# Relation attention: six batches in flight, its relation bias on GpSimd, its scores and values in tiles of TensorE

**Trace summary.** How to read it: one execution, slowest core, us unless ns; L and a number is a source line. 1 busy time by engine, 2 the same in 40 slices (tenths; PEclk the granted TensorE clock), 3 DMA queues, 4 the chain that set the end, 5 groups by cost and what they waited for, 6 DMA issues and landing times. The chain is left out here.

```text
span 2090.8 us, 28373 instructions
## 1 busy us (share of the span) xinstructions
PE 1637.3 (78%) x9448; PEld 1171.6 (56%) x9448; DVE 990.8 (47%) x2734; ACT 763.7 (37%) x2281; POOL 416.5 (20%) x381
## 2 busy tenths in 40 slices
PE   5438744889457777674889888888879999999997
PEld 3327634777345555553455555555556667777664
DVE  5624440111178888883476766666741312111142
ACT  3213310111046565563365656665652111111110
POOL 0001322000300000000243434343433320001500
PEclk7658767999767776675699998989978999999998
DMA  2134436676400000001776666666647002551100
GB/s 59 44 104 128 123 104 222 225 263 214 137 5 14 9 9 9 9 9 44 209 206 175 194 179 195 184 182 182 194 152 200 24 33 75 159 157 45 47 18 18
DMA packets 188873, 238.09 MB, mean 114 GB/s; under 512 B 30130, under 2 KB 176050, under 8 KB 188268
## 3 DMA queue, kind: packets, MB, share of 16 engines
q1 hardware_dynamic: 179820, 226.56, 35.9%
q0 software_dynamic: 8960, 10.35, 1.8%
HBM read 170.02 MB, written 69.82 MB: 115 GB/s over the span
## 5 line engine op out<-in xcount | busy, mean ns | idle before, releaser
L1404 POOL TENSOR_TENSOR f_sc<-f_sc,f_mask 112x1500 f32<-112x1500 f32 x64 | 198.9, 3107 | 325.4 <-DVE f_sc L1673 325.4
L1582 ACT ACTIVATE f_sc<-f_sc,f_nmax 112x375 f32<-112x375 f32 x256 | 154.0, 603 | 43.9 <-DVE f_nmax L1681 43.9
L1489 PEld LDWEIGHTS ps<-f_ident,f_sc 112*125 112x125 f32 x768 | 104.2, 207 | 89.5 <-issue 73.3
L2168 DVE TENSOR_TENSOR g_h<-ps,g_sil 128x448 f32<-128x448 f32 x64 | 40.0, 625 | 205.4 <-ACT g_sil L2041 205.4
L1453 PE MATMUL ps<-f_pe,f_qr 32*112 32x375 f32 x512 | 107.4, 602 | 37.6 <-DVE f_sc L1673 33.4
L1489 PE MATMUL ps<-f_ident,f_sc 112*125 112x112 f32 x768 | 127.9, 307 | 9.5 <-ACT f_pt L1575 7.0
L1111 ACT ACTIVATE d_sc<-d_sc,d_nmax 112x112 f32<-112x112 f32 x256 | 95.3, 373 | 107.0 <-DVE d_nmax L1238 107.0
L2041 ACT ACTIVATE g_sil<-ps 128x448 f32<-128x448 f32 x64 | 34.8, 544 | 248.6 <-PE ps L1936 248.6
L1673 DVE TENSOR_TENSOR f_sc<-ps,f_rel_in 112x750 f32<-112x750 f32 x128 | 114.0, 930 | 19.1 <-PE ps L1436 18.8
L1681 DVE CUSTOM_DVE_ANT_0 f_sc<-f_sc,ps 112x375 f32<-112x375 f32 x256 | 122.8, 536 | 0.0
L1575 ACT ACTIVATE f_pt<-ps 125x448 f32<-125x448 f32 x192 | 96.4, 534 | 69.4 <-PE ps L1489 69.2
(11 more groups left out here) (362 smaller groups left out, 3239.4 us busy)
## 6 DMA issues: line engine op xcount, KB each, us to landing
c_w<-in_L_ffn_W SPq DMA_DIRECT2D x42, 1024.0 KB
rel<-f_rel_out SPq DMA_DIRECT2D x64, 658.0 KB, 4.3
f_rel_in<-rel SPq DMA_DIRECT2D x64, 656.2 KB, 6.1
g_rg<-in_L_ffn_rg SPq DMA_DIRECT2D x8, 1024.0 KB, 11.5
g_ru<-in_L_ffn_ru SPq DMA_DIRECT2D x8, 1024.0 KB, 12.6
g_rd<-in_L_ffn_rd SPq DMA_DIRECT2D x8, 1024.0 KB, 10.8
b_ct<-in_ctx_T SPq DMA_DIRECT2D x16, 375.0 KB
b_cr<-in_ctx SPq DMA_DIRECT2D x16, 375.0 KB
```

Of the source, the lines that this page charges most:

```text
L1404: nc.gpsimd.tensor_tensor(part, part, mask[:, n % 2, :].unsqueeze(1).broadcast_to([S, 4, C]), ALU.mult).then_inc(s["mul"], 1)
L1489: mm = nc.tensor.transpose(ps[0:CP, t, r * S:(r + 1) * S], sc[:, 4 * g + r, c * CP:(c + 1) * CP], ident[:, :])
L1582: op = nc.scalar.activation(sc[:, h, :], sc[:, h, :], ACT.Exp, bias=nmax[:, h:h + 1], scale=-1.0, accum_out=rsum[:, b % 2, head:head + 1])
```

**Starting point.**

| what | us |
|---|---|
| median of the runs | 2095.09 |
| the profiled execution | 2092.51 |
| its span in the trace | 2090.8 |
| busy in 240 us of the stage (680 to 920): VectorE | 200.74 |
| the same: TensorE matmul | 170.78 |
| the same: ScalarE | 145.86 |
| the same: GpSimd | 10.95 |
| granted TensorE clock there, share of full | 0.72 |

**Reference program.**

```python
q = (x @ Wq.T + bq).reshape(b, s, h, hd)
k = (x @ Wk.T + bk).reshape(b, s, h, hd)
v = (x @ Wv.T + bv).reshape(b, s, h, hd)
attn_scores = jnp.einsum('bihd,bjhd->bhij', q, k) / scale
li = x @ rel_W[:, :d].T
lj = x @ rel_W[:, d:].T
logits = li[:, :, None, :] + lj[:, None, :, :] + rel_b
relation_probs = jax.nn.softmax(logits, axis=-1)
bias = jnp.einsum('bijk,hk->bhij', relation_probs, logical_bias)
gate = jax.nn.sigmoid(x @ gate_W.T + gate_b)
gate = jnp.transpose(gate, (0, 2, 1))[..., None]
attn_scores = attn_scores + gate * bias
attn_weights = jax.nn.softmax(attn_scores, axis=-1)
out = jnp.einsum('bhij,bjhd->bihd', attn_weights, v).reshape(b, s, d)
return out @ Wo.T + bo
```

**Modification.** Relation attention is written out without a loop on the chip, with work on batches n+3 to n-2 in step n. The bias is two products and a sum on GpSimd, in four rounds of four heads each; its offset goes to the shift of the exponential. The scores are sixteen matmuls on 32 rows each, four row tiles of TensorE, with queries that ScalarE masks to the even or odd head. The values go to four column tiles, straight in the turned layout, and the reciprocal sums are spread by GpSimd, turned on TensorE and multiplied in. Gathered rows are waited for one by one.

```diff
-    U = 2
+    ROW_BANK, A_BANK, V_BANK, OUT_BANK = 4, 5, 6, 7
+    KX, U, Q = 8, 4, 4
...
+                nc.gpsimd.memset(vm[:, :, :, :], 0.0).then_inc(s["vzero"], 1)
...
+                def relations(b, r):
+
+                    u, p = b % U, b % 2
+                    for name, out, k in (("rel0", rel0, 0), ("rel1", rel1, 1)):
+                        nc.gpsimd.tensor_tensor(out[:, p, r, :, :].rearrange("p (j e) s -> p j e s", j=2),
+                                                ordered(coef[:, u, :, k])[:, r, :, :].unsqueeze(3).broadcast_to([S, 2, 2, S]),
+                                                rp[:, u, k, :].unsqueeze(1).unsqueeze(1).broadcast_to([S, 2, 2, S]), ALU.mult).then_inc(s[name], 1)
+                    pool.wait_ge(s["rel0"], b * Q + r + 1)
+                    pool.wait_ge(s["rel1"], b * Q + r + 1)
+                    nc.gpsimd.tensor_tensor(rel0[:, p, r, :, :], rel0[:, p, r, :, :], rel1[:, p, r, :, :], ALU.add).then_inc(s["rel"], 1)
+
+                for n in range(-3, B + 2):
+                    if live(n + 1):
+                        pool.wait_ge(s["rp"], n + 2)
+                        pool.wait_ge(s["coef"], n + 2)
+                        if n >= 1:
+                            pool.wait_ge(s["sc"], (n - 1) * Q + Q)
+                        relations(n + 1, 0)
+                    if live(n - 2):
+                        pool.wait_ge(s["rinv"], n - 1)
+                        nc.gpsimd.tensor_copy(rx[:, :].rearrange("p (h d) -> p h d", h=H), rinv[:, :].unsqueeze(2).broadcast_to([S, H, HD])).then_inc(s["rx"], 1)
+                    if live(n + 1):
+                        relations(n + 1, 1)
+                    if live(n - 1):
+                        nc.gpsimd.tensor_tensor(x[:, (n - 1) % KX, :], x[:, (n - 1) % KX, :], bo[:, :], ALU.add).then_inc(s["h1"], 1)
...
-                        for g in range(4):
-                            mm = nc.tensor.matmul(ps[0:S, front + g, 0:4 * S], qt[:, p, g // 2, :], km[:, p, g // 2, g % 2 * 4:g % 2 * 4 + 4, :],
-                                                  start=True, stop=True)
-                        mm.then_inc(s["score"], 1)
...
-                        for h in range(H):
-                            mm = nc.tensor.matmul(ps[0:S, back, h * HD:(h + 1) * HD], pt[:, 1 - p, h, :], v[:, 1 - p, h * HD:(h + 1) * HD], start=True, stop=True)
-                        mm.then_inc(s["pv"], 1)
...
+                    for g in range(Q):
+                        for r in range(Q):
+                            rows = slice(32 * r, 32 * r + 32)
+                            mm = nc.tensor.matmul(ps[0:S, r, g * S:(g + 1) * S], qm[rows, b % U, g // 2, g % 2, :], kt[rows, b % U, g // 2, :], start=True, stop=True)
+                    mm.then_inc(s["score"], 1)
...
+                            mm = nc.tensor.matmul(ps[rows, OUT_BANK, g // 2 * S:(g // 2 + 1) * S], vm[:, b % U, g % 2, g // 2 * 128 + 32 * r:g // 2 * 128 + 32 * r + 32],
+                                                  pt[:, g, r, :], start=g % 2 == 0, stop=g % 2 == 1)
+                    mm.then_inc(s["pv"], 1)
...
+                for n in range(-3, B + 2):
+                    if live(n):
+                        scores(n)
+                    if live(n + 2):
+                        value_side(n + 2)
+                    if live(n - 1):
+                        turn_probs(n - 1, 0)
+                    if live(n - 2):
+                        turn_reciprocals(n - 2)
...
-                        for h in range(H):
-                            op = nc.scalar.activation(rel0[:, p, h, :], rp[:, p, 0, :], ACT.Identity, bias=coef[:, p, h, 2:3], scale=coef[:, p, h, 0:1])
...
+                            op = nc.scalar.activation(kt[:, u, j, :], ps[:, A_BANK, j * S:(j + 1) * S], ACT.Identity, bias=bk[:, j:j + 1])
+                        op.then_inc(s["kt"], 1)
+                        for j in range(DK):
+                            for e in range(2):
+                                op = nc.scalar.activation(qm[:, u, j, e, :], ps[:, A_BANK, (DK + j) * S:(DK + j + 1) * S], ACT.Identity,
+                                                          bias=bqm[:, j, e:e + 1], scale=pms[:, e:e + 1])
...
-                            op = nc.vector.scalar_tensor_tensor(km[:, p, j, :, :], ps[:, f + 1, j * S:(j + 1) * S].unsqueeze(1).broadcast_to([128, HG, S]),
-                                                                bk[:, j:j + 1], hm[:, :].unsqueeze(2).broadcast_to([128, HG, S]), ALU.add, ALU.mult)
...
-                            for h in range(4 * g, 4 * g + 4):
-                                op = nc.vector.scalar_tensor_tensor(rel1[:, p, h, :], rp[:, p, 1, :], coef[:, p, h, 1:2], rel0[:, p, h, :], ALU.mult, ALU.add)
-                            op.then_inc(s["rel1"], 1)
...
+                        for r in range(Q):
+                            dve.wait_ge(s["rel"], c * Q + r + 1)
+                            nc.vector.tensor_tensor(sc[:, c % 2, r, :, :], ps[0:S, r, 0:4 * S].rearrange("p (g s) -> p g s", g=Q), rel0[:, c % 2, r, :, :], ALU.add).then_inc(s["sc"], 1)
...
+                        for e in range(2):
+                            op = nc.vector.tensor_tensor(vo[:, e, :, e, :], vp[:, :, e, :], vb[:, :, e, :], ALU.add)
+                        op.then_inc(s["v"], 1)
+                    if live(o):
+                        dve.wait_ge(s["rt"], o + 1)
+                        dve.wait_ge(s["pv"], o + 1)
+                        nc.vector.tensor_tensor(att[:, :, :], ps[:, OUT_BANK, 0:DK * S].rearrange("p (k s) -> p k s", k=DK), rt[:, :, :], ALU.mult).then_inc(s["att"], 1)
```

More of the change, by code:

```diff
@@ L901, in relation_attention @@
 def relation_attention(nc, ps, a, x2, ys, slot, gate0, x4):
-    U = 2
-    NEXT, FRONT, BACK, TAIL = range(4)
     SCALE = float(HD) ** -0.5
[L910 to L921, removed]
+    WEIGHTS = 14 * 16
+    ROW_BANK, A_BANK, V_BANK, OUT_BANK = 4, 5, 6, 7
+    KX, U, Q = 8, 4, 4
     with Scope(nc) as m:
@@ L931, in relation_attention @@
         bq = m.sb("d_bq", [128, DK])
-        bqs = m.sb("d_bqs", [128, DK])
         bk = m.sb("d_bk", [128, DK])
@@ L940, in relation_attention @@
         hm = m.sb("d_hm", [128, HG])
+        pm = m.sb("d_pm", [128, 2])
+        pms = m.sb("d_pms", [128, 2])
+        bqm = m.sb("d_bqm", [128, DK, 2])
         mhalf = m.sb("d_mhalf", [S, 1])
@@ L971, in relation_attention @@
[L971 to L979, removed]
+        rl = m.sb("d_rl", [S, 2, 3, S])
@@ new lines, in relation_attention @@
+        rm = m.sb("d_rm", [S, 2, S])
+        rd = m.sb("d_rd", [S, 2, 3, S])
+        re = m.sb("d_re", [S, 2, 3, S])
+        rs = m.sb("d_rs", [S, 2, S])
+        rr = m.sb("d_rr", [S, 2, S])
+        rp = m.sb("d_rp", [S, U, 2, S])
+        rel0 = m.sb("d_rel0", [S, 2, Q, Q, S])
+        rel1 = m.sb("d_rel1", [S, 2, Q, Q, S])
+        sc = m.sb("d_sc", [S, 2, Q, Q, S])
+        top = m.sb("d_top", [S, 2, H])
+        ntop = m.sb("d_ntop", [S, 2, H])
+        shift = m.sb("d_shift", [S, 2, H])
@@ new lines, in relation_attention @@
+        rsum = m.sb("d_rsum", [S, 2, H])
+        rinv = m.sb("d_rinv", [S, H])
+        rx = m.sb("d_rx", [S, D])
+        rt = m.sb("d_rt", [128, DK, S])
+        pt = m.sb("d_pt", [S, Q, Q, S])
+        att = m.sb("d_att", [128, DK, S])
+        s = m.sems("d", "weights ones ident0 ident hm pm mhalf vzero pre x3p x3 xt xt_sb kq kt qm vside lj side v ge ge1 gt coef rl rm rd re rs"
+                   " rr rp rel0 rel1 rel score sc top ntop shift prob t_act t_dve pt_act pt_dve pv rinv rx r rt att o h1 h2 x4"
@@ L980, in relation_attention, with live, ordered @@
                    " l3_stats l3_aggr l3_vare l3_rstd ln_stats ln_aggr ln_vare ln_rstd")
+        gathered = [m.sem(f"d_gathered{u}") for u in range(B)]
         loaded = [m.sem(f"d_loaded{u}") for u in range(U)]
-        stored = [m.sem(f"d_stored{u}") for u in range(U)]
-        WEIGHTS = 14 * 16
+        stored = [m.sem(f"d_stored{u}") for u in range(KX)]
+        def live(b):
+            return 0 <= b < B
+        def ordered(view):
+            return view.rearrange("p (j r e) -> p r j e", j=2, r=Q)
@@ L997, in _ @@
                 sp.dma_start(lbias[:, :, :], a["L1_attn_logical_bias"].partition_broadcast(S)).then_inc(s["weights"], 16)
[L998 to L1017, removed]
+                for b in range(U):
+                    sp.dma_start(xr[:, b, :], x2[b]).then_inc(loaded[b], 16)
+                for n in range(-3, B + 2):
+                    if live(n + 3 + U):
+                        sp.wait_ge(s["x3p"], n + 4)
+                        sp.dma_start(xr[:, (n + 3) % U, :], x2[n + 3 + U]).then_inc(loaded[(n + 3) % U], 16)
+                    if live(n - 2):
+                        sp.wait_ge(s["x4"], n - 1)
+                        sp.dma_start(x4[n - 2], x[:, (n - 2) % KX, :]).then_inc(stored[(n - 2) % KX], 16)
+                for p in range(KX):
+                    sp.wait_ge(stored[p], 16 * (B // KX))
             @block.gpsimd
```

(199 more changed lines are left out.)

247 lines of the change are left out of this document (75 added, 172 removed).

**Predicted.** VectorE was taken to bound the stage before and after, closely followed by GpSimd. 16 x (23.9 - 17.0) = 110 us, less about 20 for filling and draining, is 90 off 2095: 2005 us, range 1978 to 2045.

**Outcome.** The kernel now needs 2.9% less time.

The changed kernel takes 2034.60 us (median of 2 runs, 2032.84 to 2036.36) against 2095.09 us: a ratio of 0.9709, 95% interval 0.9685 to 0.9734, or 60.5 us less. Its profiled execution has a span of 2034.6 us, against 2090.8.

What follows compares the result with a forecast made beforehand.

Steps and rivals of the forecast that it cites:

- VectorE bounds the stage before: Relation attention stage, kernel before: VectorE busy 200.74 of 240 us, 20.0 of each 23.9 us batch; about 3.9 us is waiting.
- VectorE still bounds after it, followed by GpSimd: Changed stage: VectorE at about 14.4 us a batch remains the bound, closely followed by GpSimd at about 13.5.
- In-order waits leave 2 to 3 us over the busiest engine: 17.0 us a batch: Changed stage: six batches in flight hide most of the chain, waits among five engines leave 2 to 3 us; 17.0 a batch.
- 20 us for filling and draining: Ends of the changed stage: three steps ahead and two behind cost about 20 us, taken off the 110 us gain.
- The prices of single operations: Changed stage: GpSimd operations of 448 elements 0.93 us each, twelve a batch; totals GpSimd 13.5, ScalarE some 10, VectorE 14.4 us.
- The strongest way to the other side: GpSimd broadcasts run at twice the estimate, 25 us a batch in all; GpSimd bounds, kernel about 2130 us; no separate chance given.

**Why the prediction was right, and where its reasons were not.**

It forecast 2005 us in a range of 1978 to 2045; 2034.6 lies inside, in the direction forecast, with two thirds of the gain. That it came inside is in part luck: its two statements on what bounds the kernel failed, the steps gave 68.6 us where it had 110, and only the width of the range and 8 us of cheaper filling and draining kept the time inside.

**The main cause.** The kernel before spent 23.9 us a batch because its lists tied the work into one serial round, with only one other batch beside it. One step of it in the timeline of the kernel before:

```profile
742.14 2.02 DVE L1238 TENSOR_REDUCE d_nmax<-d_sc 112x16 f32<-112x1792 f32 x1
744.20 0.39 ACT L1111 ACTIVATE d_sc<-d_sc,d_nmax 112x112 f32<-112x112 f32 x1 [6.78 <-DVE d_nmax L1238]
...
750.28 1.70 PE L1074 MATMUL ps<-d_ident,d_sc 112*112 112x112 f32 x16
751.82 3.17 PE L1083 MATMUL ps<-d_km,d_qt 128*112 128x448 f32 x8
754.83 3.35 PE L1090 MATMUL ps<-d_v,d_pt 112*112 112x16 f32 x32
755.03 6.05 ACT L1132 ACTIVATE d_rel<-d_rp,d_coef 112x112 f32<-112x112 f32 x16 [2.03 <-DVE d_rp L1205]
758.76 0.63 PE L1094 MATMUL ps<-d_ident,d_at 112*128 112x112 f32 x2 [0.59 <-DVE d_at L1218]
760.99 0.34 ACT L1137 ACTIVATE d_att<-ps 128x224 f32<-128x224 f32 x1
761.37 2.05 PE L1098 MATMUL ps<-d_wo,d_att 128*112 128x256 f32 x4 [1.98 <-ACT d_att L1137]
763.46 0.43 DVE L1229 TENSOR_TENSOR d_h<-ps,d_h 112x256 f32<-112x256 f32 x1 [0.82 <-PE ps L1098]
763.80 2.21 DVE L1234 TENSOR_TENSOR d_sc<-ps,d_rel 112x448 f32<-112x448 f32 x4
766.04 2.02 DVE L1238 TENSOR_REDUCE d_nmax<-d_sc 112x16 f32<-112x1792 f32 x1
```

The maximum of one batch releases its sixteen exponentials (744.20 to 750.2), these the turned probabilities, behind which stand the next batch's scores and then the values; the values are turned again, ScalarE evicts them only behind its sixteen bias operations (from 759.4 to 761.0 they wait for it), TensorE projects, VectorE adds the projection, and only behind that addition does its list have the score additions and the maximum of the next batch, 23.90 us after the last. Taking the whole relation bias out of it, 6.0 us of ScalarE and 4.0 us of VectorE a batch, gave only 2073.2 against 2093.9 us. The change spreads that round over six batches; with the bias put back on ScalarE and VectorE the spread kernel takes 2058.8 against 2090.3, a ratio of 0.9859 where the change has 0.9709. So in round numbers half of the gain is the spreading with its new scores and values, and the other half comes once GpSimd has the bias as well. That second half is measured, but its mechanism is partly open: with the bias put back the steady step is only 0.24 us longer, and most of the loss lies in five steps of 21.9 to 23.5 us; over the stretch with three of them the granted TensorE clock was 0.73, against 0.77 in the five steps before it. The parts were not separated further: row-tiled scores, column-tiled values and masked queries were not run by themselves, and neither was another order of the lists with two batches in flight.

**"VectorE bounds the stage before."** This step failed. VectorE was busy 84% of the time, but with 4.0 us of its work a batch left out the kernel before took 2092.5 against 2093.9 us. The busy time turned into waiting for the projection, 47.6 us of 240 in place of 8.2. A share of 84% was read as a bound; the round above was the thing to follow, and in it the eviction that stands behind ScalarE's bias.

**"VectorE still bounds after it, followed by GpSimd."** This failed too. With the maximum cut from 2.01 to 0.41 us the changed kernel takes 2032.4 us; with 4.5 us a batch off GpSimd, 2026.3 us (as ratios to the kernel before 0.9726 and 0.9701, where the change has 0.9709). With ScalarE's exponentials only moved ahead of a wait, it takes 2006.2 us (0.9597). The limit is a relay: TensorE turns probabilities while ScalarE waits, ScalarE does the next exponentials while TensorE waits, and VectorE's eviction and normalisation close the round, 20.47 us in the steady part. At 18.2 us, with the exponentials moved, VectorE is 91% busy; whether it bounds that kernel was not tried.

**"In-order waits leave 2 to 3 us over the busiest engine: 17.0 us a batch."** This is the term that was mis-sized. The step is 19.33 us on average and 20.47 steady, 5.5 above VectorE's 15.0 busy (146.51 of 200 us). At 17.0 the steps would have given 103.5 us over the 15 intervals; they gave 68.6. The orders of the lists were allowed 2 to 3 us, with no step followed round them.

**"20 us for filling and draining."** It was 12.4 us, which gave 8 back.

**The prices of single operations were nearly right.** GpSimd's products take 0.95 us, where 0.93 was estimated for products and sums alike; its sums take 1.13, and all of it comes to 14.3 us a step (13.5 forecast). ScalarE has 9.7 us (some 10), VectorE 15.0 (14.4). The strongest way to the other side, broadcasts on GpSimd at twice the price, fell with that: 0.95 and not 1.86 us.

**What was not thought of** is that VectorE and GpSimd hold each other up. In the changed kernel the normalisation of the input, 0.41 us before, has a median of 1.15 us, and it stands on the relay. With GpSimd's additions left out it takes 405 ns again, and TensorE's wait for it is 0.74 us a step shorter: about what taking 4.5 us a batch off GpSimd gave (0.6 us a step on average, 0.9 in the steady part). The Trainium skill, SBUF — State Buffer, section Who interferes with whom, has it that VectorE and GpSimd share a pair of ports that one holds for a whole instruction, that `tensor_scalar` can contend for it, that VectorE operations with two SBUF inputs do so with a GpSimd instruction that reads SBUF, and `tensor_reduce` never on this chip. By that rule the trace agrees: the 256-element normalisation (1.15 for 0.41 us) and, in the kernel with the exponentials moved, the product of two SBUF tiles (1.09 for 0.39 us) are stretched, while the maximum keeps its 2.01 us beside GpSimd's operations.

**What to carry to other kernels.**

An engine that is 84% busy may still bound nothing: before pricing work taken from it, follow one step round the ordered lists and ask what the freed engine would wait for next. Count the relay the change leaves behind, not only the busy time of each engine; six batches in flight do not help where one list puts an operation that another engine needs behind one that must wait. Look for idle gaps in the same list first: moving eight exponentials of each batch into a 6.5 us gap was worth 23 to 28 us more beside the change's 60.5, with no work added; a part of it may be the faster TensorE (granted clock 0.81 against 0.75). And where an engine off the round still reaches into it, as GpSimd does through VectorE's normalisation, look at the durations of the operations on the round and not only at the waits.

**What the runs showed of the hardware.**

These are the rows of two tiles in two kernels (views of source lines; ns min/median/max, first and last start us): first the changed kernel, then the one with the exponentials moved ahead.

```profile
L1339 DVE TENSOR_SCALAR d_x<-d_x,d_agg x16: 411/1151/1162, 577.6 to 858.8; 112x256 f32<-112x256 f32 x16
...
L1334 DVE TENSOR_TENSOR d_coef<-d_lbias,d_gt x16: 207/610/611, 588.5 to 874.8; 112x48 f32<-112x48 f32 x16
```

```profile
L1348 DVE TENSOR_SCALAR d_x<-d_x,d_agg x16: 404/1251/1256, 654.1 to 893.3; 112x256 f32<-112x256 f32 x16
...
L1345 DVE TENSOR_TENSOR d_rp<-d_re,d_rr x16: 391/1092/1098, 590.4 to 852.0; 112x224 f32<-112x224 f32 x16
```

The minimum is the time without a GpSimd operation beside it, the median the time with one. Even 48 elements take 610 for 207 ns. The recorded ends suggest that the wait is for the rest of GpSimd's instruction and not for a share: in the changed kernel one of these is recorded from 773.78 to 774.39 us, and GpSimd's product ends at 774.33. Which operations are hit depends on where they fall against GpSimd's list: the same normalisation of the output, 407 ns in the changed kernel, where GpSimd was waiting when it began, has a median of 1251 ns once ScalarE's list is reordered.

A sum of two plain tiles is dearer on GpSimd than a product of two broadcast views of the same 448 elements: medians of 1132 and 940 ns in the changed kernel.
